# Three Chebyshev products: a ring of four gather groups, indices read from the edge records, GpSimd's part written out

### What does this kernel compute?

```python
def prop(h):
    return norm * jax.ops.segment_sum((h * norm)[src], dst, num_segments=n)
X0 = x
X1 = -re_norm * prop(X0) + X0 * (re_norm - 1.0)
X2 = -2.0 * re_norm * prop(X1) + X1 * 2.0 * (re_norm - 1.0) - X0
Xt = jnp.concatenate([X0, X1, X2], axis=1)
return jax.nn.relu(Xt @ W.T + b)
```

### What does the change do?

The rows of a product go into a ring of DEEP = 4 groups in place of two. The copies of row numbers and ScalarE's part are gone: each gather reads its column of 128 row numbers in the edge records, 7 words apart. GpSimd's loop is written out, 208 groups with 8 gathers each, and waits for the product of four groups before. One-hots and sums keep two buffers; VectorE's and TensorE's loops go through four groups at a time. VectorE's order is now `hot` of a group, then `add` of the group before it, where it was two of `hot` and then two of `add`.

`wait` issues a wait only where the value is a loop expression or above zero; `is_group` is false only for a negative number. Both stood in the kernel before.

```diff
@@ -837,19 +837,15 @@
 
 def propagate(nc, g, name, rec, tmap, table, accs, messages=None):
 
-
-
-
     groups = NC // GRP
     with Phase(nc, name) as ph:
-        at = [ph.sb(f"at{b}", [P, GRP], I32) for b in range(2)]
-        rows = [ph.sb(f"rows{b}", [P, GRP, D]) for b in range(2)]
+        rows = [ph.sb(f"rows{b}", [P, GRP, D]) for b in range(DEEP)]
         oh = [ph.sb(f"oh{b}", [P, GRP, LO]) for b in range(2)]
         sums = [ph.ps(f"sums{b}", [LO, GRP, D]) for b in range(2)]
-        at_ready, oh_ready, mm_done = ph.sem("at_ready"), ph.sem("oh_ready"), ph.sem("mm_done")
+        oh_ready, mm_done = ph.sem("oh_ready"), ph.sem("mm_done")
         added, steps_s = ph.sem("added"), ph.sem("steps")
         started = ph.sem("started")
-        got = [ph.pool_dma_sem(f"got{b}") for b in range(2)]
+        got = [ph.pool_dma_sem(f"got{b}") for b in range(DEEP)]
         src = SourceSums(nc, g, ph, *messages) if messages else None
         with nc.Block() as block:
             @block.sync
@@ -861,36 +857,17 @@
                         for b in range(2):
                             src.load(sp, t, b, False)
 
-            @block.scalar
-            def _(act):
-                def stage(t, first):
-                    for b in range(2):
-                        if not first:
-                            act.wait_ge(got[b], GRP * 16 * t)
-                        nc.scalar.copy(at[b][:, :], rec[:, bass.ds((2 * t + b) * GRP, GRP), SRC].bitcast(I32)
-                                       ).then_inc(at_ready, 1)
-
-                stage(0, True)
-                with act.Fori(1, groups // 2) as t:
-                    stage(t, False)
-
             @block.gpsimd
             def _(pool):
-                def gather(t, first):
-                    for b in range(2):
-                        pool.wait_ge(at_ready, 2 * t + b + 1)
+                for n in range(groups):
+                    b = n % DEEP
+                    if n >= DEEP:
+                        pool.wait_ge(mm_done, n - DEEP + 1)
                         pool.sem_inc(started, 1)
-                        if not first:
-                            pool.wait_ge(mm_done, 2 * t + b - 1)
-                            pool.sem_inc(started, 1)
-                        for c in range(GRP):
-                            pool.indirect_dma_start(rows[b][:, c, :], None, table[:, :],
-                                                    bass.IndirectOffsetOnAxis(ap=at[b][:, c:c + 1], axis=0)
-                                                    ).then_inc(got[b], 16)
-
-                gather(0, True)
-                with pool.Fori(1, groups // 2) as t:
-                    gather(t, False)
+                    for c in range(GRP):
+                        at = rec[:, n * GRP + c, SRC:SRC + 1].bitcast(I32)
+                        pool.indirect_dma_start(rows[b][:, c, :], None, table[:, :],
+                                                bass.IndirectOffsetOnAxis(ap=at, axis=0)).then_inc(got[b], 16)
 
             @block.vector
             def _(dve):
@@ -899,63 +876,56 @@
                 if src:
                     src.clear(dve)
 
-                def hot(t, b, first):
-                    if not first:
-                        dve.wait_ge(mm_done, 2 * t + b - 1)
-                    nc.vector.tensor_tensor(oh[b][:, :, :], bc(g.iota[:, 0:LO], 1, [P, GRP, LO]),
-                                            bc(rec[:, bass.ds((2 * t + b) * GRP, GRP), DLO], 2, [P, GRP, LO]),
+                def hot(n, b):
+                    wait(dve, mm_done, n - 1)
+                    nc.vector.tensor_tensor(oh[b % 2][:, :, :], bc(g.iota[:, 0:LO], 1, [P, GRP, LO]),
+                                            bc(rec[:, bass.ds(n * GRP, GRP), DLO], 2, [P, GRP, LO]),
                                             ALU.is_equal).then_inc(oh_ready, 1)
-
-                def add(t, b):
-                    dve.wait_ge(mm_done, 2 * t + b + 1)
-                    add_tiles(nc, dve, steps_s, 1, 2 * t + b, tmap, accs,
-                              [sums[b][:, c:c + 1, :] for c in range(GRP)], ALU.add)
+                    if src:
+                        src.hot(dve, n, b % 2, isinstance(n, int) and n < 2)
+
+                def add(n, b):
+                    dve.wait_ge(mm_done, n + 1)
+                    add_tiles(nc, dve, steps_s, 1, n, tmap, accs,
+                              [sums[b % 2][:, c:c + 1, :] for c in range(GRP)], ALU.add)
                     dve.sem_inc(added, 1)
-
-                def src_add(n, b):
                     if src:
-                        src.add(dve, n, b)
-
-                for b in range(2):
-                    hot(0, b, True)
-                    if src:
-                        src.hot(dve, b, b, True)
-                add(0, 0)
-                src_add(0, 0)
-                add(0, 1)
-                with dve.Fori(1, groups // 2) as t:
-                    for b in range(2):
-                        hot(t, b, False)
-                        if src:
-                            src.hot(dve, 2 * t + b, b, False)
-                        if b == 0:
-                            src_add(2 * t - 1, 1)
-                    add(t, 0)
-                    src_add(2 * t, 0)
-                    add(t, 1)
-                src_add(groups - 1, 1)
+                        src.add(dve, n, b % 2)
+
+                def group(n, b):
+                    hot(n, b)
+                    if is_group(n - 1):
+                        add(n - 1, (b - 1) % 2)
+
+                for b in range(DEEP):
+                    group(b, b)
+                with dve.Fori(1, groups // DEEP) as t:
+                    for b in range(DEEP):
+                        group(DEEP * t + b, b)
+                add(groups - 1, 1)
                 if src:
                     src.join(dve)
                 join_tables(nc, dve, steps_s, accs)
 
             @block.tensor
             def _(pe):
-                def product(t, first):
-                    for b in range(2):
-                        pe.wait_ge(oh_ready, 2 * t + b + 1)
-                        pe.wait_ge(got[b], GRP * 16 * (t + 1))
-                        if not first:
-                            pe.wait_ge(added, 2 * t + b - 1)
-                        for c in range(GRP):
-                            last = nc.tensor.matmul(sums[b][:, c, :], oh[b][:, c, :], rows[b][:, c, :],
-                                                    start=True, stop=True)
-                        last.then_inc(mm_done, 1)
-                        if src:
-                            src.product(pe, t, b, first)
-
-                product(0, True)
-                with pe.Fori(1, groups // 2) as t:
-                    product(t, False)
+                def product(t, b):
+                    n = DEEP * t + b
+                    pe.wait_ge(oh_ready, n + 1)
+                    pe.wait_ge(got[b], GRP * 16 * (t + 1))
+                    wait(pe, added, n - 1)
+                    for c in range(GRP):
+                        last = nc.tensor.matmul(sums[b % 2][:, c, :], oh[b % 2][:, c, :], rows[b][:, c, :],
+                                                start=True, stop=True)
+                    last.then_inc(mm_done, 1)
+                    if src:
+                        src.product(pe, DEEP // 2 * t + b // 2, b % 2, isinstance(n, int) and n < 2)
+
+                for b in range(DEEP):
+                    product(0, b)
+                with pe.Fori(1, groups // DEEP) as t:
+                    for b in range(DEEP):
+                        product(t, b)
 
 
 def out_scale(nc, g, degs):
```

### What did one profiled run look like?

The page is one execution under the profiler, slowest core; times in us unless marked ns, Lnnn a source line. Parts: engine busy times, 40 slices in busy tenths (PEclk is TensorE's granted clock), DMA queues, the critical chain, the costliest instruction groups (busy, mean ns, idle before and its releaser), DMA issues. The chain is left out here.

```text
span 23665.3 us, 278070 instructions
## 1 busy us (share of the span) xinstructions
PE 12777.5 (54%) x63839; PEld 11466.1 (48%) x63840; DVE 13599.1 (57%) x34964; ACT 2155.3 (9%) x5199; POOL 17026.7 (72%) x16546
## 2 busy tenths in 40 slices
PE   2222666677655555666633333334655699983332
PEld 2222666677654444666533323334654697442222
DVE  8886777677766665444422222223666654238887
ACT  0000111111110000000000000000212122210000
POOL 5776777577767777777377767775777677747777
PEclk7665666555567776555555555555556555555555
DMA  5001100011111111111100020002111212667777
GB/s 182 3 3 63 57 14 14 14 41 41 41 44 47 47 47 40 37 37 37 18 13 13 12 14 13 12 12 14 29 29 29 28 29 83 190 197 225 227 227 206
DMA packets 905954, 1436.39 MB, mean 61 GB/s; under 512 B 415170, under 2 KB 604057, under 8 KB 879758
## 3 DMA queue, kind: packets, MB, share of 16 engines
q0 software_dynamic: 608256, 803.77, 15.0%
q1 hardware_dynamic: 297511, 630.68, 8.7%
HBM read 854.70 MB, written 586.40 MB: 61 GB/s over the span
## 5 line engine op out<-in xcount | busy, mean ns | idle before, releaser
L1733 POOL DMA_INDIRECT sum_rows<-corners,cells x1664 | 1898.0, 1141 | 734.1 <-issue 460.0
L887 POOL DMA_INDIRECT cheb11p_rows<-table,cheb11p_at x1664 | 1657.4, 996 | 860.6 <-issue 491.4
L2254 POOL DMA_INDIRECT msgs<-msg_out,msg_at x1632 | 1806.2, 1107 | 591.5 <-issue 515.6
L1700 POOL DMA_INDIRECT cell_s<-hold x1664 | 1717.7, 1032 | 645.4 <-issue 550.3
L2069 POOL DMA_INDIRECT cells<-toc_pay,toc_at x1664 | 1639.4, 985 | 664.5 <-issue 522.4
L809 POOL DMA_INDIRECT rec_d<-wide,recs x1664 | 1722.8, 1035 | 546.7 <-issue 514.4
L887 POOL DMA_INDIRECT cheb02p_rows<-table,cheb02p_at x1664 | 1691.4, 1016 | 575.4 <-issue 502.4
L887 POOL DMA_INDIRECT cheb12p_rows<-table,cheb12p_at x1664 | 1657.8, 996 | 584.5 <-issue 493.2
L1251 POOL DMA_INDIRECT att_rows<-table_fst,att_at x1664 | 1630.7, 980 | 510.7 <-issue 507.0
L584 POOL DMA_INDIRECT rec_s<-scats_rec,scats_at x1568 | 1586.0, 1011 | 522.4 <-issue 494.4
L1810 PE MATMUL sum_sums<-acc 128*125 128x32 f32 x3328 | 737.2, 396 | 1715.9 <-issue 1185.8
(11 more groups left out here) (441 smaller groups left out, 33294.6 us busy)
## 6 DMA issues: line engine op xcount, KB each, us to landing
corners<-wide SPq DMA_DIRECT2D x200, 1050.0 KB
cells<-fill_fill SPq DMA_DIRECT2D x96, 578.0 KB
msg_pay<-cells SPq DMA_DIRECT2D x204, 272.0 KB, 2.8
msgs<-fill_fill SPq DMA_DIRECT2D x208, 256.0 KB
cheb02p_msg_rows<-msgs SPq DMA_DIRECT2D x208, 256.0 KB, 2.7
rec_d<-fill_fill SPq DMA_DIRECT2D x104, 304.0 KB
toc_raw<-rec_d SPq DMA_DIRECT2D x104, 304.0 KB
fse<-att_rows SPq DMA_DIRECT2D x208, 144.0 KB, 1.8
```

The lines of the kernel that those rows point to most:

```text
L887: pool.indirect_dma_start(rows[b][:, c, :], None, table[:, :], bass.IndirectOffsetOnAxis(ap=at[b][:, c:c + 1], axis=0)).then_inc(got[b], 16)
L1700: pool.indirect_dma_start(table[:, :], bass.IndirectOffsetOnAxis(ap=rows(j), axis=0), cells(j), None, bounds_check=P * NC - 1, oob_is_err= ...
L1733: pool.indirect_dma_start(rows[b][:, c, 0:W], None, corners[:, :], bass.IndirectOffsetOnAxis(ap=cells[:, j, 0:1].bitcast(I32), axis=0)).th ...
L2254: pool.indirect_dma_start(msgs[:, :], bass.IndirectOffsetOnAxis(ap=at[b][:, c:c + 1], axis=0), out[b][:, c, :], None, bounds_check=P * NC - 1,
```

### How fast was the old version?

| | us |
|---|---|
| time, median of 3 runs (23648.51 to 23660.73) | 23649.29 |
| the profiled execution's own time | 23667.1 |
| its span | 23665.3 |
| busy: GpSimd (POOL) | 17026.7 (72%) |
| busy: VectorE (DVE) | 13599.1 (57%) |
| busy: TensorE (PE) | 12777.5 (54%) |
| busy: ScalarE (ACT) | 2155.3 (9%) |
| cheb02p, first to last gather's start | 9283.1 to 11519.1 |
| cheb11p, first to last gather's start | 11837.5 to 14037.1 |
| cheb12p, first to last gather's start | 14079.5 to 16279.4 |
| attention scores, first to last gather's start | 16465.6 to 18603.9 |

### Did it help?

Run time stayed within half a per cent, down by 0.17%.

With the change the kernel takes 23610.55 us (median of 22 runs, 23598.76 to 23626.41) where the kernel before took 23652.60 us beside it (22 runs): the ratio is 0.9983, interval 0.9976 to 0.9989, so 42 us less. The forecast was 23560 us.

The account below looks back on a forecast made before the run. The prediction took each product as bound by GpSimd, which starts 1,664 gathers one after another. Its terms, -110 - 3 + 36, gave about -77 us, leaned further to 23560 us, range 23440 to 23640 us.

Parts of the forecast that it names:

- The waits: GpSimd's idle time in the three products: a ring of four hides late rows, 37 us off each, about 110 us.
- The stretched gathers: Gathers caught by VectorE's one-hot tiles: single tiles cost 18 us more in each of cheb11p and cheb12p, nothing in cheb02p.
- slower case: Single tile at worst phase, 0.97 us every group: 115 us more in two products, 83 in cheb02p, about 23850 us.
- The copy ahead of the first gather: Index copy before each product's first gather leaves the chain: 1 us less each, 3 us in the sum.
- indices in place and written-out code: GpSimd's gathers reading the index column in place, as the corner gather does, and its written-out code: no cost given.
- The lean from -77 to -90 us: Forecast moved beyond the sum of about -77 us, to 23560 us, since the attention's stretch is only 60 us.

### Why was the prediction right in direction and too high in gain?

The main cause of the measured 42 us: the change raises four landing semaphores in turn in place of two, and that alone, put into the kernel before with two row buffers and nothing else changed but loops that go through four groups at a time, took 66 us off (ratio 0.9973). Longer gathers took 49 us back in the trace: 42 us in cheb11p and cheb12p, where VectorE now builds its one-hot tiles one at a time, and 7 us in cheb02p, from a cause that stays open. In the trace the three products lost 112 us of idle time, gained 49 us of gathers and 29 us behind the last gather, which leaves 34 us less. With two semaphores and two row buffers put back, the rest of the change made the kernel slower than it was before (ratio 1.0012, interval 1.0002 to 1.0022). The row buffers themselves gave nothing that the runs can tell: with two of them and four semaphores the ratio was 0.9985, with four of each it was 0.9983.

The measured 23610.55 us lie inside the stated range, 23440 to 23640 us, but the likeliest time meant a gain of 89 us, and the gain of 42 us, 0.17%, fell to "within 0.2%" (chance 0.22), where 0.72 stood on more.

**The waits, forecast at 110 us less.** GpSimd's idle time within the three products fell by 112 us (from 546, 543 and 543 us to 507 us each). The size was right and the reason was not, so the agreement is luck. The prediction said that the rows of a group arrive about 11 us after its last gather, so that a ring of four would hide it. In the body of a product they arrive 1.4 us after the last gather of their group has ended, in the median of both kernels; the 11 us holds only for the last few groups. Two thirds of the idle time, about 75 us, were 14 pauses in each product, about 2 us long, after every 112 gathers. They came back when the changed kernel got two buffers and two semaphores again, and went with four semaphores over two buffers; the two kernels were 67 us apart on one chip. The other third, about 37 us, were mostly waits ahead of the last groups, for rows that landed late.

**What follows the last gather, not in the sum.** This is the step that failed: the prediction took each microsecond that GpSimd stops waiting as a microsecond of the product. At the end of every product 57 chunks of 128 padding entries gather one and the same row, and they land more slowly than GpSimd issues them: in the changed kernel TensorE's products for the last two groups of cheb11p start 12.7 us apart, against about 10.5 us for a group of gathers. There the landings set the end, and GpSimd, no longer held back by two buffers, only reaches its last gather sooner: TensorE's last start comes 9 to 10.5 us later after it, 29 us over the three products. So most of the third of the idle time that lay ahead of the last groups came back behind them. With padding that gathers spread rows the last group's product began 3.5 us after the last gather and the kernel was 59 us faster than the changed one by its ratio, so the end does hang on that row.

**The stretched gathers, forecast at 18 us more in two products and nothing in the third.** Measured: 21.3, 20.6 and 6.9 us. A single tile in each group costs about 0.5 us (1678.4 us of gathers against 1,664 x 0.945 us, over 208 groups), as estimated: here the mechanism and the size were right. With VectorE's order put back the gathers of the two products were 21 and 22 us shorter than with single tiles on the same chip, and the kernel gained 28 us by its ratio, 16 us by the medians, neither clear of noise. The third product, cheb02p, builds two tiles in a row in either order and gained nothing by that; its 6.9 us cannot be put down to the tiles' order, as its gathers also took 7.7 us more in the kernel before with four semaphores and VectorE untouched. Part of what the other two gained went into the padding at the end, where the last product began 4.6 us later after the last gather in cheb11p. (The prediction's 118 us of stretch for cheb02p before are 120 by the means that it names, and the longest gather is 1.98 us, not 1.9; only its slower case uses them.)

**The copy ahead of the first gather, 1 us each; indices in place and written-out code, nothing.** These held, nearly: the copy was worth less than 1 us. In cheb12p the wait before the first gather grew by 8.7 us while the product before it ended 9.1 us later after its own last gather, so about 0.4 us are left for the copy. The median gather takes 945 ns against 944, and no idle stretch longer than an issue is left.

**The lean from -77 to -90 us.** It took the attention scores' 60 us of stretch as a sign that the products might fare as well. They did not (1009 ns a gather against 977). Had the 29 us and the 7 us of cheb02p been in the sum, and the lean left out, it would have read -41 us.

**The slower case.** A single tile locked to the worst phase, every group's gather stretched by 0.97 us, did not happen: it was 0.5 us for a group.

What stays open is what the pauses are. In the kernel before, other phases that raise two landing semaphores or one show them too (1.0 to 1.7 us after every 112 scatters of the target records, about 3 us after every 113 scatters of the cell records, with one semaphore), and the attention scores and the corner gather, with four, show none but two at the padding (0.8 and 1.7 us). That goes with the number of semaphores in every case seen; why, no run tells.

### What carries over to other kernels?

Look for a rhythm in an engine's idle time before naming its cause: a pause after every so many instructions, at the same place whatever the buffers do, is hardly a wait for data, and one small change at a time can show what it hangs on. Where an engine is sped up, follow the product past its last instruction: if the data it asked for land later than it asks, its gain ends in a longer wait behind it. Padding that reads one address is not free; spread over the table, its rows land as fast as any others (2.4 us).

### What did the runs show of the hardware?

- Gathers of 128 rows from one address kept the 16 DMA engines 80% busy or more in nearly all slices of such a stretch, at 9 to 11 GB/s, and landed at one in 1.6 us (12.7 us for a group of 8), slower than GpSimd issued them; in the last 130 us of cheb11p the median landing was 7.3 us after the issue. With rows spread over the table the engines were 9.8% busy at 12 GB/s, and a gather landed after 2.4 us.
- With two landing semaphores raised in turn, GpSimd's gathers paused 1.8 to 2.7 us after every 112; with four there was no such pause in the body of a product.
- A gather that begins while VectorE builds a one-hot tile (two inputs in SBUF), 0.08 to 1.08 us into its 1.20 us, ends 0.82 us after the tile does: 156 gathers of cheb11p in the changed kernel. A gather that was already running when the tile began kept its 0.95 us (144 of 145 such pairs), and the tile took no more than 1.23 us. In the changed kernel, on the timeline of VectorE and GpSimd:

```profile
13132.20 1.20 DVE L881 TENSOR_TENSOR cheb11p_oh<-iota,hold 128x1000 f32<-128x1000 f32 x1 [0.30 <-DVE acc L1119]
13132.46 1.76 POOL L869 DMA_INDIRECT cheb11p_rows<-table,hold  x1 [0.30 <-issue]
```

The tile ends at 13133.40 and the gather at 13134.22. Of two tiles in a row a gather that begins in the first waits for the first alone: with VectorE's order put back, a pair from 13014.55 to 13016.86 us met a gather that had begun at 13015.23 and ended at 13016.57, before the pair did.

```profile
13014.55 2.31 DVE L882 TENSOR_TENSOR cheb11p_oh<-iota,hold 128x1000 f32<-128x1000 f32 x2 [0.64 <-DVE acc L1127]
13015.23 1.34 POOL L869 DMA_INDIRECT cheb11p_rows<-table,hold  x1 [0.30 <-issue]
```

The Trainium skill (SBUF — State Buffer, "Who interferes with whom") says that a VectorE instruction with two inputs in SBUF contends with a GpSimd instruction that reads SBUF, and that the one that comes second waits until the other has finished. The traces agree where the gather comes second: 1.76 us for the gather that met the tile, 0.95 us for its neighbours. Where the tile came second it waited hardly at all: 1.20 us in the median, 1.23 us at most.
